# A recurrence whose state is written in place and handed over in two parts, with the side work laid out every 120 steps

**Profiler page.** One profiled execution on the slowest core, in us unless ns is written; L12 is line 12 of the kernel. 1 busy time (PEld: TensorE's weight loads), 2 busy tenths in 40 slices (PEclk: granted clock), 3 DMA queues, 4 the chain that ended last, 5 costly groups with the idle time before them and its releaser, 6 DMA issues.

```text
span 5038.5 us, 200509 instructions; the slowest of 8 cores (5013.5 to 5038.5 us)
## 1 busy us (share of the span) xinstructions
PE 4365.5 (87%) x80240; PEld 2722.2 (54%) x80240; DVE 2559.3 (51%) x10875; ACT 1423.3 (28%) x2277; POOL 1170.9 (23%) x2608
## 2 busy tenths in 40 slices
PE   6768877898989989898989989898989899898976
PEld 1245554565656555565656565555656565655543
DVE  1358755555554555555555555555555555555500
ACT  1041075422314141412314041414123140402133
POOL 1211132212222131313122221313132222212122
PEclk9879999999998999999999999999999999999988
DMA  7324367141322313041322213040413222130344
GB/s 209 97 81 131 98 196 196 36 118 46 95 69 63 101 28 115 24 128 36 99 65 78 86 53 111 20 124 24 122 42 97 67 78 86 45 110 24 112 148 153
DMA packets 227338, 454.51 MB, mean 90 GB/s; under 512 B 55664, under 2 KB 56304, under 8 KB 223280
## 3 DMA queue, kind: packets, MB, share of 16 engines
q1 hardware_dynamic: 221312, 416.14, 27.7%
q0 software_dynamic: 5104, 25.55, 1.9%
HBM read 407.56 MB, written 33.55 MB: 88 GB/s over the span
## 4 chain that ended last, share of the span: by engine, by line
PE 62%; DVE 14%; issue 7%; ACT 4%; DVEq 3%; ACTq 2%; DMA 2%; POOL 0%; POOLq 0%; SPq 0%
PE ps_sc L1027 39%; PE ps_f L1127 10%; PE ps_p L1150 9%; DVE s_tp L750 9%; DVE y_s L753 4%; DVEq L756 2%; ACTq L871 2%; PE ps_f L1053 1%; PE ps_f L1129 1%; ACT sfc L941 1%; DMA h<-W_proj 1%; DVEq L751 1%; ACT junk L814 1%; ACT junk L812 1%; ACT zt L860 0%
## 5 line engine op out<-in xcount | busy, mean ns | idle before, releaser
L1027 PE MATMUL ps_sc<-wrT,y_s 128*2 128x256 bf16 x65504 | 2178.3, 274 | 459.4 <-DVE y_s L753 396.1
L1027 PEld LDWEIGHTS ps_sc<-wrT,y_s 128*2 128x2 bf16 x65504 | 1470.7, 84 | 1250.2 <-issue 1100.9
L750 DVE STREAM_TRANSPOSE s_tp<-ps_sc 128x256 f32<-128x256 f32 x2047 | 921.5, 450 | 1418.4 <-PE ps_sc L1027 1406.5
L564 POOL TENSOR_SCALAR y_fm<-y_s 128x16 bf16<-128x16 bf16 x2048 | 529.8, 259 | 3401.3 <-DVE y_s L753 3375.5
L753 DVE TENSOR_TENSOR_SCAN y_s<-s_tp,s_cst 128x16 bf16<-128x16 f32 x4094 | 574.8, 182 | 158.0 <-issue 7.0
L1174 PE MATMUL ps_sc<-wrT,wgT 128*128 128x256 bf16 x3972 | 558.0, 277 | 0.0
L1127 PE MATMUL ps_f<-actT,wring 128*128 128x256 bf16 x4096 | 542.0, 277 | 18.1 <-ACT sfc L941 15.9
L1150 PE MATMUL ps_p<-wring,h 128*128 128x512 bf16 x2048 | 522.8, 382 | 2.1 <-DMA wring<-wqpr_h 1.9
L742 DVE TENSOR_TENSOR s_dec<-y_s,dec 128x32 f32<-128x32 bf16 x2047 | 413.1, 202 | 187.6 <-issue 15.5
L964 ACT ACTIVATE h<-ps_f,bfc_fm,vecs 128x256 bf16<-128x256 f32 x512 | 288.7, 564 | 700.7 <-PE ps_f L1129 700.2
L746 DVE TENSOR_TENSOR s_cst<-s_dec,uv_st 128x32 f32<-128x32 f32 x2047 | 398.7, 195 | 163.7 <-issue 12.9
(11 more groups left out here) (187 smaller groups left out, 2436.7 us busy)
## 6 DMA issues: line engine op xcount, KB each, us to landing
wring<-wqfc_h SPq DMA_DIRECT2D x512, 256.0 KB, 3.4
wring<-wqpr_h SPq DMA_DIRECT2D x512, 256.0 KB, 2.8
h<-W_fc SPq DMA_DIRECT2D x64, 512.0 KB, 3.8
h<-W_proj SPq DMA_DIRECT2D x64, 512.0 KB, 4.2
wmodf<-wmod POOLq DMA_DIRECT2D x24, 1024.0 KB, 7.2
xg<-x SPq DMA_DIRECT2D x32, 512.0 KB, 4.1
x<-x SPq DMA_DIRECT2D x32, 512.0 KB, 3.8
out<-x SPq DMA_DIRECT2D x32, 512.0 KB, 2.9
```

The source lines that it names most:

```text
L564: gp.tensor_scalar(y_fm[:, h0:h0 + 16], y_s[:, 32 * (t % 4) + 1:32 * (t % 4) + 32:2], 1.0, None, op0=ALU.mult).then_inc(s_hist, 1)
L750: ve.transpose(s_tp[:, 16:272], ps_sc[:, o:o + 256])
L1027: mm = te.matmul(ps_sc[32 * j:32 * j + 2, o:o + 256], y_s[:, yk:yk + 17:16], wrT[:, k * D + 256 * j:k * D + 256 * (j + 1)], start=(k == 0) ...
```

**Starting point.**

| | us |
|---|---|
| median of 3 runs | 5042.6 (5028.49 to 5053.64) |
| profiled execution, its own time | 5040.01 |
| its span on the slowest core (core 6) | 5038.5 |
| spans of the eight cores | 5013.5 to 5038.5 |
| TensorE busy | 4365.5 (87%) |
| VectorE busy | 2559.3 (51%) |
| ScalarE busy | 1423.3 (28%) |
| GpSimd busy | 1170.9 (23%) |

**Task.**

```python
# x: (16, 2048, 1024); mod: six (16, 1, 1024) vectors from silu(c) @ wmod
h = layernorm(x) * (1 + ca) + sa
z = sigmoid(h @ Wg.T + bg)
def step(s, inp):                       # 2048 steps, one after the other
    x_t, z_t = inp
    error = x_t - (s @ Wr.T + br)
    s_new = decay_factor * s + (1 - decay_factor) * (z_t * error)
    return s_new, s_new
y = layernorm(scan(step, 0, (h, z))) * ln_w + ln_b
x = x + ga * (y @ Wo.T + bo)
h = layernorm(x) * (1 + cb) + sb
h = gelu(h @ q8(W_fc).T + b_fc + 2 * (h @ A_fc.T) @ B_fc.T)         # 1024 -> 4096
x = x + gb * (h @ q8(W_proj).T + b_proj + 2 * (h @ A_proj.T) @ B_proj.T)
```

**Patch.**

- The state is no longer kept in `y_s` and copied by GpSimd. `uv_st`, which holds the inputs of the steps, has three blocks in place of two, and the scans write each new state over the input of its step; step matmuls and output projection read it there.
- VectorE's turn is in two parts: transpose and scans of chunks 0 to 4 (`KA = 5`), signalled by `s_ya`, then of chunks 5 to 7, signalled by `s_y`. TensorE begins on the first signal and waits for the second ahead of chunk 5.
- From block 2 on, side work is spread over 120 steps in place of 128.
- The first feed-forward layer (288 matmuls a block) has 36 portions of 8 matmuls in place of 32 of 9.
- GpSimd's operations of 512 columns (256 in two sequences for the gate) become operations of half that size; each waits, while there are steps, until the first part of the state before its step is signalled (`pace_gpsimd`).
- Variances and negated means of the normalizations move from VectorE to ScalarE and GpSimd; `tmpo` has four parts in place of two, `hmp` three in place of two.

```diff
-GS_AT, WO_AT, TG_AT, ATT_AT, Z_AT = 4, 2, 22, 25, 28
-LN2_AT, T2_AT, LF_AT, FC_AT = 33, 44, 49, 50
-LP_AT, PR_AT, OUT_AT, GX_AT = 83, 84, 117, 60
+GS_AT, WO_AT, TG_AT, ATT_AT, Z_AT = 4, 2, 20, 23, 28
+LN2_AT, T2_AT, LF_AT, FC_AT = 29, 43, 47, 48
+FCN = 36
+LP_AT, PR_AT, GX_AT, XB_AT = 85, 86, 60, 90
+BLK = 120
+KA = 5
+UV = 4096
+US = UV + 32
...
+    def span(w):
+
+        return 128 if w < LAG else BLK
+
+    def first(w):
+
+        return 128 * w if w < LAG else 128 * LAG + BLK * (w - LAG)
+
+    def slot(t):
+
+        return (t // 128 % 3) * US + (t % 128) * 32
...
-    def hist_gpsimd(gp, t):
-        h0 = (t // 128 % 3) * YS + (t % 128) * 16
-        gp.wait_ge(s_y, 2 * (t + 1))
-        if t >= 384 and t % 128 == 0:
-            gp.wait_ge(s_wo, 2 * (t // 128 - 2))
-        gp.tensor_scalar(y_fm[:, h0:h0 + 16], y_s[:, 32 * (t % 4) + 1:32 * (t % 4) + 32:2],
-                         1.0, None, op0=ALU.mult).then_inc(s_hist, 1)
+    def pace_gpsimd(gp, t):
+
+        if t < NCH * 128:
+            gp.wait_ge(s_ya, 2 * t)
...
-                if po - 1 in ATTS:
-                    att_gpsimd(gp, c, (po - 1 - ATT_AT) // 2)
...
+                q = po - ATT_AT - 1
+                if 0 <= q < 8 and 0 <= c < NCH:
+                    pace_gpsimd(gp, first(w) + po)
+                    att_gpsimd(gp, c, q // 2, q % 2)
...
     def step_vector(ve, t):
-        prev, cur, o = 32 * ((t - 1) % 4), 32 * (t % 4), 512 * (t % 2)
-        uv = (t // 128 % 2) * UV + (t % 128) * 32
-        ve.tensor_tensor(s_dec[:], y_s[:, prev:prev + 32], dec2[:], op=ALU.mult)
+        prev, cur, o = slot(t - 1), slot(t), 512 * (t % 2)
+        ve.tensor_tensor(s_dec[:], uv_st[:, prev:prev + 32], dec2[:], op=ALU.mult)
         ve.drain()
         if t % 128 == 0:
             ve.wait_ge(s_uv, KC * (t // 128 + 1))
-        ve.tensor_tensor(s_cst[:], s_dec[:], uv_st[:, uv:uv + 32], op=ALU.add)
-        if t >= 4:
-            ve.wait_ge(s_hist, t - 3)
+        ve.tensor_tensor(s_cst[:], s_dec[:], uv_st[:, cur:cur + 32], op=ALU.add)
         ve.wait_ge(s_mm, t)
-        ve.transpose(s_tp[:, 16:272], ps_sc[:, o:o + 256])
-        ve.drain()
-        for g in range(2):
-            ve.tensor_tensor_scan(y_s[:, cur + 16 * g:cur + 16 * g + 16],
-                                  s_tp[:, g:g + 241:16], s_cst[:, 16 * g:16 * g + 16],
-                                  0.0, ALU.mult, ALU.add).then_inc(s_y, 1)
+        for k0, k1, sem in ((0, KA, s_ya), (KA, KC, s_y)):
+            ve.transpose(s_tp[:, 16 + 32 * k0:16 + 32 * k1], ps_sc[:, o + 32 * k0:o + 32 * k1])
+            ve.drain()
+            for g in range(2):
+                ve.tensor_tensor_scan(uv_st[:, cur + 16 * g + 2 * k0:cur + 16 * g + 2 * k1],
+                                      s_tp[:, g + 32 * k0:g + 32 * k1 - 15:16],
+                                      s_cst[:, 16 * g + 2 * k0:16 * g + 2 * k1],
+                                      0.0, ALU.mult, ALU.add).then_inc(sem, 1)
         ve.drain()
...
     def step_tensor(te, t):
-        prev, o = 32 * ((t - 1) % 4), 512 * (t % 2)
+        prev, o = slot(t - 1), 512 * (t % 2)
         for k in range(KC):
             if k == 0:
+                te.wait_ge(s_ya, 2 * t)
+            if k == KA:
                 te.wait_ge(s_y, 2 * t)
             yk = prev + 2 * k + 1
             for j in range(4):
-                mm = te.matmul(ps_sc[32 * j:32 * j + 2, o:o + 256], y_s[:, yk:yk + 17:16],
+                mm = te.matmul(ps_sc[32 * j:32 * j + 2, o:o + 256], uv_st[:, yk:yk + 17:16],
                                wrT[:, k * D + 256 * j:k * D + 256 * (j + 1)],
                                start=(k == 0), stop=(k == KC - 1), skip_group_check=True)
...
-    def fc_tensor(te, c, j):
...
+    def fc_tensor(te, c, q):
+
+        for m in range(8 * q, 8 * q + 8):
+            j, k = m // 9, m % 9
```

More of the change, by code:

```diff
@@ L383, in build_program @@
         c.__exit__(None, None, None)
[L386 to L389, removed]
+    uv_st = A("uv_st", [128, 3 * US], BF16)
     s_tp = A("s_tp", [128, 514], F32)
@@ L396, in build_program @@
     zt = A("zt", [128, 2 * 256], F32)
-    hmp = A("hmp", [128, 2 * 256], F32)
+    hmp = A("hmp", [128, 3 * 256], F32)
     x1 = A("x1", [128, 4 * D], F32)
@@ L404, in build_program @@
     spr = A("spr", [128, 256], BF16)
-    tmpo = A("tmpo", [128, 2 * 512], F32)
+    tmpo = A("tmpo", [128, 4 * 512], F32)
     junk = A("junk", [128, D], BF16)
@@ L414, in build_program @@
     mxc = h3[:, 4096:4352].bitcast(F32)
-    s_y, s_mm, s_hist = S("s_y"), S("s_mm"), S("s_hist")
-    s_gx, s_gs, s_gv, s_gd, s_gm, s_gn, s_gt, s_ge = (
-        S("s_gx"), S("s_gs"), S("s_gv"), S("s_gd"), S("s_gm"), S("s_gn"), S("s_gt"), S("s_ge"))
+    s_ya, s_y, s_mm = S("s_ya"), S("s_y"), S("s_mm")
+    s_gx, s_gd, s_gi, s_gm, s_gn, s_gt, s_ge = (
+        S("s_gx"), S("s_gd"), S("s_gi"), S("s_gm"), S("s_gn"), S("s_gt"), S("s_ge"))
     s_zmm, s_zev, s_u, s_uv = S("s_zmm"), S("s_zev"), S("s_u"), S("s_uv")
@@ L426, in build_program @@
         S("s_xl"), S("s_xa"), S("s_wo"), S("s_gr"), S("s_yv"), S("s_yd"), S("s_ym"), S("s_att"), S("s_wev"))
-    s_as, s_av, s_ad, s_am, s_an, s_xb, s_at, s_ae = (
-        S("s_as"), S("s_av"), S("s_ad"), S("s_am"), S("s_an"), S("s_xb"), S("s_at"), S("s_ae"))
+    s_ad, s_ai, s_am, s_an, s_xb, s_at, s_ae = (
+        S("s_ad"), S("s_ai"), S("s_am"), S("s_an"), S("s_xb"), S("s_at"), S("s_ae"))
     s_lf, s_sf, s_lp, s_sp = S("s_lf"), S("s_sf"), S("s_lp"), S("s_sp")
@@ L431, in build_program, with fc_last @@
         S("s_fmm"), S("s_gelu"), S("s_pmm"), S("s_pev"), S("s_om"), S("s_oa"), S("s_out"))
-    ATTS = range(ATT_AT, ATT_AT + 8, 2)
-    OUTS = range(OUT_AT, OUT_AT + 8, 2)
     ZS = range(Z_AT, Z_AT + 2 * KC, 2)
+    def span(w):
[4 more added lines that the diff above has]
+        return (t // 128 % 3) * US + (t % 128) * 32
     def yi(k, b):
-        return 8 * b + k
+        return 16 * b + 2 * k + 1
+    def fc_last(j):
+        return (9 * j + 8) // 8
     def granules(po):
@@ L528, in main_sync @@
             c = w - LAG
-            for po in range(128):
+            for po in range(span(w)):
                 if po == GX_AT and w + 2 < NCH:
@@ L544, in main_sync @@
                             q_store_sync(sy, g)
+                if po == GX_AT + 2 and 0 <= c + 1 < NCH:
+                    out_x_sync(sy, c + 1)
                 if c < 0:
                     continue
[L547 to L553, removed]
+                if c and po in (9, 17):
+                    store_sync(sy, c - 1, (po - 9) // 8)
+                for i in range(FC):
+                    if po == FC_AT - 4 + fc_last(i) - 1:
+                        ring_sync(sy, c, i)
+                    if po == PR_AT - 5 + i:
+                        ring_sync(sy, c, FC + i)
         store_sync(sy, NCH - 1, 0)
@@ L568, in uv_gpsimd @@
+    def uv_gpsimd(gp, c, e, b):
         n = 8 * c + e
-        uv3 = uv_st[:, (c % 2) * UV:(c % 2 + 1) * UV].rearrange("p (t x) -> p x t", x=32)
-        cu = 2 * e
-        hm = hmp[:, (n % 2) * 256:(n % 2 + 1) * 256]
+        uv3 = uv_st[:, (c % 3) * US:(c % 3) * US + UV].rearrange("p (t x) -> p x t", x=32)
+        cu = 16 * b + 2 * e
+        hm = hmp[:, (n % 3) * 256 + b * 128:(n % 3) * 256 + (b + 1) * 128]
         gp.wait_ge(s_u, n + 1)
-        gp.tensor_tensor(uv3[:, cu + 1:cu + 18:16, :], hm.rearrange("p (b t) -> p b t", b=NB),
-                         uv3[:, cu:cu + 17:16, :], op=ALU.mult).then_inc(s_uv, 1)
@@ L588, in att_gpsimd, with quarter, x_bias_gpsimd @@
-    def att_gpsimd(gp, c, i):
-        b, hh, o = i // 2, i % 2, (c % 2) * 2 + i // 2
-        xs = x1[:, o * D + hh * 512:o * D + (hh + 1) * 512]
+        op = gp.tensor_tensor(uv3[:, cu + 1, :], hm, uv3[:, cu, :], op=ALU.mult)
+        if b:
+            op.then_inc(s_uv, 1)
+    def quarter(c, i, h):
+        b, lo = i // 2, i % 2 * 512 + h * 256
+        return b, slice(((c % 2) * 2 + b) * D + lo, ((c % 2) * 2 + b) * D + lo + 256), slice(b * D + lo, b * D + lo + 256)
+    def x_bias_gpsimd(gp, c, i, h):
+        b, xs, bs = quarter(c, i, h)
+        gp.wait_ge(s_xl, 16 * (2 * c + b + 1))
+        op = gp.tensor_tensor(x1[:, xs], x1[:, xs], bo_rep[:, bs], op=ALU.add)
+        if h:
+            op.then_inc(s_xa, 1)
@@ L591, in att_gpsimd, with x_bias2_gpsimd @@
+    def x_bias2_gpsimd(gp, c, i, h):
+        b, xs, bs = quarter(c, i, h)
+        gp.wait_ge(s_an, 2 * c + b + 1)
+        op = gp.tensor_tensor(x1[:, xs], x1[:, xs], bp_rep[:, bs], op=ALU.add)
+        if h:
+            op.then_inc(s_xb, 1)
+    def att_gpsimd(gp, c, i, h):
+        b, xs, bs = quarter(c, i, h)
         gp.wait_ge(s_att, 4 * c + i + 1)
         gp.wait_ge(s_xa, 4 * c + i + 1)
-        gp.tensor_tensor(xs, xs, tmpo[:, (i % 2) * 512:(i % 2 + 1) * 512], op=ALU.add).then_inc(s_wev, 1)
@@ new lines, in att_gpsimd, with out_scale_gpsimd, out_add_gpsimd @@
+        if h:
+            op.then_inc(s_wev, 1)
+    def out_scale_gpsimd(gp, c, i, h):
```

(221 more changed lines are left out.)

58 lines of the change are left out of this document (7 added, 51 removed).

**Forecast.** The prediction took the kernel to be bound for most of its span by the turn of the recurrence: 321 us before it, 2047 steps of 2.09 us (4280 us) and a 130 us tail sum to about 4730 us, range 4560 to 4900.

**Outcome.** The edit cost 0.68% of the run time.

The changed kernel takes 5071.8 us (median of 20 runs) against 5030.3 us (median of 20 runs of the kernel before): 1.0068 times the time, 95% interval 1.0044 to 1.0092. It is slower by 0.7%, where 6% less was forecast.

What follows compares the result with a forecast made beforehand.

Steps and rivals of the forecast that it cites:

- The undisturbed step: Recurrence step without interference from side work: 2.12 us before, forecast 2.00 us, as the next matmuls wait for five eighths of the state.
- a small stall at chunk 5: TensorE waiting for the second transpose and scans after its first 20 matmuls: up to 0.1 us may come back.
- The tail: Time after the last scan: 235 us before, forecast 130 us, one block of 115 us and some 15 us of output.
- The excess over the undisturbed step: Average time a step takes beyond an undisturbed one: forecast to rise from 0.07 to 0.09 us, giving 2.09 us a step.
- The strongest way to slower: Second part beside GpSimd's operations holds TensorE at the sixth chunk every step: 2.26 us a step, 5080 us; slower 0.03.
- 0.4 us of added VectorE work: VectorE in each step: 0.4 us more work out of 0.76 us of idle, so hidden work shows more often.

**Why the prediction was wrong.**

The main cause of the slowdown: each operation of GpSimd was started by the signal of the first part, so that it lay exactly beside VectorE's second scans. Beside an operation of 256 columns they took 0.79 us in place of 0.24, TensorE stood at chunk 5 with 12 of 32 matmuls to go, and the step took 2.50 us in place of 1.99. With the operations started by the signal of the second part, and nothing else changed, the kernel took 4841.2 us in place of 5071.8 (0.960 of before instead of 1.007). With 40 of the 56 operations of a block cut to 8 columns at unchanged starts it took 4811.2 us.

Point by point:

- **The undisturbed step: right in size, from two small misses that cancel.** The forecast was 2.00 us: 0.10 us less by a first transpose of 0.35 us, 0.06 us less by scans of 0.22 us, and a small stall at chunk 5 given back. Measured: 1.99 us, with the transpose at 0.35 us, but scans of 0.26 us and no stall. That is worth 241 us.
- **The tail: right.** Forecast 130 us in place of 235, because one block is left in place of two; measured 129. The kernel with the turn in one part again, which keeps the blocks of 120 steps and has an undisturbed step of 2.11 us, took 0.977 of before.
- **The excess over the undisturbed step: the step that failed.** The forecast raised it from 0.07 to 0.09 us; it grew from 0.077 to 0.262 us, 379 us in all. The forecast knew the mechanism, a vector addition stretched from 0.19 to 0.70 us beside a GpSimd operation, and priced one case at "some tenths". But 0.02 us more on average, at 0.5 us a case, is one step in 25. It did not follow the wait of the diff to its place in the step. The first scans end and signal 0.25 us before the second ones start, GpSimd takes that long to begin, and its operation of 0.73 us then covers them. Nor did it count: 56 operations a block, hardly ever two in a step, where the kernel before had 28 of twice the size, besides its small copies, and 0.76 us of VectorE's idle time to hide them in. Such operations start in 817 of the 2,046 steps. These steps take 2.44 us on average and lie 363 us above the undisturbed step, against 65 us in the kernel before: 298 of the 379 us.
- **The strongest way to slower** had the right place (TensorE held at the sixth chunk with GpSimd's operations beside the second part), but was given 3 in 100. It put 0.26 us on every step, for 2.26 us and 5080 us. That the mean came out at 2.258 us is chance: 817 steps lose 0.44 us each, and of the other 1,229 steps 849 stay at 2.00 us.
- **What the sum also missed.** The forecast took 0.4 us of added VectorE work off 0.76 us of idle time, which is right as far as it goes; but the shorter step takes its 0.12 us off the same idle time, and 0.26 us is left. Other work that it had hidden came out. In the first block VectorE makes a reduction of 0.69 us in each step, and the first transpose then starts without any idle time ahead of it:

```profile
382.49 0.69 DVE L703 TENSOR_REDUCE h<-h 128x1 f32<-128x512 f32 x1 [0.16 <-issue]
...
383.09 0.18 DVE L753 TENSOR_TENSOR s_dec<-uv_st,dec 128x32 f32<-128x32 bf16 x1
...
383.35 0.19 DVE L757 TENSOR_TENSOR s_cst<-s_dec,uv_st 128x32 f32<-128x32 f32 x1
383.45 0.35 DVE L760 STREAM_TRANSPOSE s_tp<-ps_sc 128x160 f32<-128x160 f32 x1
```

There the mean step went from 2.18 to 2.38 us, although few operations of GpSimd's run. With the turn in one part again it was 2.15 us, and with GpSimd's row operations cut to 8 columns it stayed at 2.39 us: this part belongs to the second transpose and scans, not to GpSimd. The first two blocks have 66 us more excess than before.

With GpSimd's operations moved behind the second scans, the kernel takes 4841 us: inside the forecast's range of 4560 to 4900 us, 111 us above its 4730. In the trace of that kernel (a span of 4866 us) the 817 steps in which an operation starts still lie 123 us above the undisturbed step, and the other steps 204 us, where the forecast allowed 184 us for all of them.

The Trainium skill has this interference in "SBUF — State Buffer", section "Who interferes with whom": a VectorE instruction with two inputs in SBUF contends with a GpSimd instruction that reads SBUF, and one with at most one such input, outside the two-port modes, does not. The traces agree: scans and additions, with two inputs, were held (0.24 to 0.79 us, 0.19 to 0.68 us). Transposes, with their one input in PSUM, were not: in the kernel without the pace wait 426 of them lie for 0.2 us or more beside such an operation of GpSimd's, and none of these took over 0.351 us, where the longest of all transposes there took 0.352 us.

What stays open: what each of the blocks of 120 steps, the portions of 8 matmuls, the state in place and the moved statistics of the normalizations brings alone; only their sum was run. Of the excess in steps without an operation of GpSimd's (92 us before, 173 us after), only those of the first block were looked into.

**What to carry to other kernels.**

When a turn is split so that the second half runs in the shadow of another engine, that half is still on the path: count the slack at the point where the consumer waits for it (here next to nothing at chunk 5: scans 0.55 us longer made the step 0.51 us longer), and start interfering work behind it, not on the first half's signal. A semaphore that paces background work sets which instruction is hit; draw one step with the background operation in it at its true length before choosing the signal. And idle time of an engine off the path is a stock that hides stretches and odd work: when a change uses it up (0.76 to 0.26 us a step here), price everything that was hidden in it.

**What was not expected of the hardware.**

What an operation of GpSimd's costs depends on when it comes: the same operation of 0.73 us cost a step 0.50 us beside the second scans, 0.14 us when it came half a microsecond later, and nothing in the turn of one part.

The hold does not always last as long as the operation is recorded. In the kernel before, the timeline has:

```profile
2671.13 1.37 POOL L573 TENSOR_TENSOR uv_st<-hmp,uv_st 128x256 bf16<-128x256 f32 x1
...
2671.40 0.66 DVE L742 TENSOR_TENSOR s_dec<-y_s,dec 128x32 f32<-128x32 bf16 x1
...
2672.14 0.19 DVE L746 TENSOR_TENSOR s_cst<-s_dec,uv_st 128x32 f32<-128x32 f32 x1
```

The multiplication was held until 2672.06, 0.93 us after the start of GpSimd's operation, and the addition at 2672.14 was not held, though the operation is recorded until 2672.50. All 24 multiplications and additions held by such an operation in that trace end 0.41 to 0.45 us ahead of its recorded end. The Trainium skill, "SBUF — State Buffer", section "SBUF: two separate sides", says that whoever starts first has the shared ports for the whole instruction. For the 256-column operations on rows the trace agrees, with the scans' end 0.02 to 0.10 us behind the operation's; for this one, with its bf16 output, the recorded span is longer than the hold. Whether the ports come free early or the record runs on past the work is not shown.
